# A gate's logits moved from TensorE to GpSimd products and VectorE sums

## The edit

The gate's weights are loaded once, repeated on all 128 partitions, as `wgb` (288 x 4 per partition), at the start of the second layer's attention. For each tile of 128 tokens GpSimd multiplies the normed row, each feature repeated four times, with `wgb` into `gprod` (1152 elements per partition), and VectorE sums `gprod` over the features, with a stride of four elements, into the row's four logits. The products stand in GpSimd's step after the powers for the layer norms, and the sums in VectorE's step after the products with the attention's gate. TensorE's transposes and products for the logits, ScalarE's copies to `hT` and VectorE's copies of the logits are gone, and TensorE's waits for those copies with them.

```diff
@@ -109,7 +109,6 @@
         bup_first = sb("bup_first", [P, MCH])
         bup_all = sb("bup_all", [P, EXPERTS, MCH])
         bup = [sb(f"bup{i}", [P, MCH]) for i in range(2)]
-        wg = sb("wg", [P, 3, EXPERTS])
         stats = [sb(f"stats{k}", [P, 2, 6]) for k in range(2)]
         meanvar = [sb(f"meanvar{k}", [P, 2, 2]) for k in range(2)]
         vareps = [sb(f"vareps{k}", [P, 2]) for k in range(2)]
...
@@ -228,7 +227,6 @@
         ada_at = r.at
         o = [r.take(f"o{t}", [P, D]) for t in range(2)]
         os5 = r.take("os5", [P, 5, BLK], F32R)
-        hT = [r.take(f"hT{t}", [P, 3, P]) for t in range(2)]
         r = Region(rest_at + 3 * 3 * 4 * MB)
         wrawC = r.take("wrawC", [P, HID])
         wraw_at = r.at - 4 * HID
...
@@ -238,6 +236,10 @@
         gelu_hi = [r.take(f"gelu_hi{i}", [P, MB], F32R) for i in range(3)]
         gelu_lo = [r.take(f"gelu_lo{i}", [P, MB], F32R) for i in range(3)]
         assert r.at <= wraw_at
+
+
+        wgb = Region(dn_at[1] + 2 * 2 * 4 * HEADS * SEQ).take("wgb", [P, D, EXPERTS])
+        gprod = [Region(rest_at + 12800).take("gprod0", [P, D, EXPERTS]), Region(wraw_at).take("gprod1", [P, D, EXPERTS])]
...
@@ -273,8 +275,6 @@
         gemm = [ctx.enter_context(nc.psum_tensor(f"gemm{i}", [P, 512], F32)) for i in range(2)]
         tbank = [ctx.enter_context(nc.psum_tensor(f"tbank{i}", [P, 512], F32)) for i in range(2)]
 
-
-        logits_ps = [probT_ps[:, 512 * t + 3 * P:512 * t + 3 * P + EXPERTS] for t in range(2)]
         prefix_ps, count_ps = scores[:, 512:512 + 4 * EXPERTS], scores[:, 544:544 + EXPERTS]
         up_ps = [scores[:, 0:MB], scores[:, MB:2 * MB]]
         down_ps = [probT_ps[:, 0:D], probT_ps[:, 512:512 + D], gemm[0][:, 0:D], gemm[1][:, 0:D]]
...
@@ -388,8 +388,8 @@
             sp.dma_start(X[TAIL:TAIL + 1, XADA + 12:TILES, :].rearrange("p j n -> p (j n)"), b_ada[1].unsqueeze(0)).then_inc(wada_in[2], 16)
 
         def load_wg(sp):
-            sp.dma_start(wg[:, 0:2, :], w_gate[0:2 * P, :].rearrange("(s p) n -> p s n", p=P)).then_inc(wg_in, 16)
-            sp.dma_start(wg[0:TAIL, 2, :], w_gate[2 * P:D, :]).then_inc(wg_in, 16)
+            sp.dma_start(wgb[:, :, :].rearrange("p c e -> p (c e)"),
+                         w_gate.rearrange("c e -> (c e)").unsqueeze(0).to_broadcast([P, D * EXPERTS])).then_inc(wg_in, 16)
 
         def load_bup(sp):
             sp.dma_start(bup_first[:, :], b_up[0].rearrange("(m p) -> p m", p=P),
...
@@ -637,6 +637,8 @@
                         start_sync(sp)
                     mod_load(sp, moda_bc, mod_a[l], 0, moda_in)
                     if l:
+                        load_wg(sp)
+                    if l:
                         for b in range(2):
                             gate_load(sp, l, b)
                         mod_load(sp, modf_bc, mod_f[l], 0, modf_in)
...
@@ -654,7 +656,6 @@
                                 gate_load(sp, 0, b)
                             mod_load(sp, modf_bc, mod_f[0], 0, modf_in)
                         if s == 2:
-                            load_wg(sp)
                             load_bup(sp)
                         if s == 3:
                             sp.wait_ge(ada_mm, 12)
...
@@ -736,6 +737,17 @@
                         ge(pool, (ln_x, ln_h)[k], 2 * L + 2 * b)
                         pool.tensor_tensor(rstd[k][:, :], vareps[k][:, :], mhalf[:, :], ALU.pow).then_inc(ln_rstd[k], 1)
 
+                    def gate_products(b):
+                        landed()
+                        if b == 0:
+                            pool.wait_ge(wg_in, 16)
+                        for t in range(2):
+                            pool.wait_ge(ln_h, 2 * L + 2 * b + t + 1)
+                            ge(pool, lg_sb, 2 * (b - 1) + t + 1)
+                            row = row_tile(b, t)[:, H0:PAYLOAD]
+                            pool.tensor_tensor(gprod[t][:, :, :], row.unsqueeze(2).to_broadcast([P, D, EXPERTS]), wgb[:, :, :],
+                                               ALU.mult).then_inc(lg_mm, 1)
+
                     def scatter(b):
                         pool.wait_ge(pos_done, group_of(b) + 1)
                         pool.wait_ge(wt_done, group_of(b) + 1)
...
@@ -774,6 +786,9 @@
                         b = at(s, ST_LN2)
                         if b is not None:
                             pow_rstd(1, b)
+                        b = at(s, ST_GATE)
+                        if l and b is not None:
+                            gate_products(b)
                         if s >= NB + ST_PV:
                             for b in scattered(s, False):
                                 scatter(b)
...
@@ -867,23 +882,12 @@
                                 act.wait_ge(qk_mm, NQK * (L + b) + n + 1)
                                 act.activation(qkT[q][:, g, :], gemm[n % 2][:, 0:BLK], ACT.Copy).then_inc(qk_sb, 1)
 
-                    def gate_rows(s):
-                        b = at(s, ST_GATE)
-                        if l and b is not None:
-                            for t in range(2):
-                                ge(act, lg_mm, 2 * (b - 1) + t + 1)
-                                act.wait_ge(ht_mm, 2 * b + t + 1)
-                                bank = probT_ps[:, 512 * t:512 * t + 3 * P]
-                                act.activation(hT[t][:, 0:2, :].rearrange("p s k -> p (s k)"), bank[:, 0:2 * P], ACT.Copy).then_inc(ht_sb, 1)
-                                act.activation(hT[t][0:TAIL, 2, :], bank[0:TAIL, 2 * P:3 * P], ACT.Copy).then_inc(ht_sb, 1)
-
                     def body(s):
                         probs(s, 0)
                         probs(s, 1)
                         exps(s, 0)
                         for t in range(2):
                             values(s, t)
-                        gate_rows(s)
                         queries_keys(s, range(0, 2))
                         for t in range(2):
                             attn_high(s, t)
...
@@ -1124,11 +1128,6 @@
                         softmax_shift(s, 1, 1)
                         if 0 in norms:
                             ln1(norms[0])
-                        gate = at(s, ST_GATE)
-                        if l and gate is not None:
-                            for t in range(2):
-                                dve.wait_ge(lg_mm, 2 * gate + t + 1)
-                                dve.tensor_copy(row_tile(gate, t)[:, 0:EXPERTS], logits_ps[t]).then_inc(lg_sb, 1)
                         attn_low(s, 0)
                         attn_low(s, 1)
                         norm_low(s, 0)
...
@@ -1148,6 +1147,12 @@
                                 ge(dve, x_attn, 2 * L + 2 * (b - 1) + t + 1)
                                 dve.wait_ge(pj_mm, 2 * L + 2 * b + t + 1)
                                 dve.tensor_tensor(y[:, t, :], tbank[t][:, 0:D], gate_bc[:, 2 * (b % 2) + t, :], ALU.mult).then_inc(y_gate, 1)
+                        gate = at(s, ST_GATE)
+                        if l and gate is not None:
+                            for t in range(2):
+                                dve.wait_ge(lg_mm, 2 * gate + t + 1)
+                                dve.tensor_reduce(out=row_tile(gate, t)[:, 0:EXPERTS], in_=gprod[t][:, :, :].rearrange("p c e -> p e c"),
+                                                  axis=AX.X, op=ALU.add).then_inc(lg_sb, 1)
                         if routed(s) is not None:
                             rank(routed(s))
...
@@ -1184,8 +1189,6 @@
                         pe.wait_ge(os_one, 2 * (l + 1))
                         pe.wait_ge(h_one, 4)
                         pe.wait_ge(w2_done, 10 * (l + 1))
-                        if l:
-                            pe.wait_ge(wg_in, 32)
 
                     def ada_products(n0):
                         for n in range(n0, n0 + 3):
...
@@ -1226,9 +1229,6 @@
                         b = at(s, ST_LN1)
                         if b is not None:
                             pe.wait_ge(h_lo, 4 * L + 4 * b + 2 * c + 2)
-                        b = at(s, ST_GATE)
-                        if l and b is not None:
-                            pe.wait_ge(lg_sb, 2 * b + c + 1)
 
                     def prob_transposes(s, t):
                         b = at(s, ST_PV)
...
@@ -1301,26 +1301,6 @@
                                                    vbd[i][:, 2 * t + half, n, :], start=True, stop=True)
                             mm.then_inc(pv_mm, 1)
 
-                    def gate_transposes(s):
-                        b = at(s, ST_GATE)
-                        if l and b is not None:
-                            for t in range(2):
-                                pe.wait_ge(ln_h, 2 * L + 2 * b + t + 1)
-                                if at(s, ST_PV) is not None:
-                                    pe.wait_ge(pt_sb, 4 * L + 4 * at(s, ST_PV) + 3 + t)
-                                else:
-                                    free(s - 1, t)
```

(18 more changed lines are left out.)

## The program it belongs to

```python
xn = _modulate(_ln(x), sh_mlp, sc_mlp)
xf = xn.reshape(-1, C)                      # 4096 x 288
gate_logits = xf @ w_gate                   # 288 x 4
topk_logits, topk_idx = jax.lax.top_k(gate_logits, TOP_K)
gates = jax.nn.softmax(topk_logits, axis=-1)
...
moe = jnp.einsum('te,etc->tc', cw, eo).reshape(B, N, C)
return x + g_mlp[:, None, :] * moe
```

## Baseline

| | |
|---|---|
| median of three runs | 1640.35 us (1637.49 to 1640.73) |
| profiled execution | 1638.84 us, span 1636.9 us |
| mean granted TensorE clock | 0.954 |
| busy over the span: TensorE, VectorE, ScalarE, GpSimd | 93%, 63%, 42%, 25% |
| 820 to 900 us (second layer's attention): TensorE busy | 80.00 us, clock 1.00 |
| the same stretch: VectorE, ScalarE, GpSimd busy | 63.67, 47.94, 25.32 us |
| 980 to 1045 us (its last steps): TensorE busy | 49.69 of 65 us, clock 0.68 |
| the same stretch: VectorE, GpSimd busy | 37.21, 24.28 us |

### Its profile

The page is one execution under the profiler, slowest core; times in us unless marked ns, Lnnn a source line. Parts: engine busy times, 40 slices in busy tenths (PEclk is TensorE's granted clock), DMA queues, the critical chain, the costliest instruction groups (busy, mean ns, idle before and its releaser), DMA issues. The chain is left out here.

```text
span 1636.9 us, 37897 instructions
## 1 busy us (share of the span) xinstructions
PE 1517.4 (93%) x15123; PEld 1393.0 (85%) x15123; DVE 1036.2 (63%) x2547; ACT 694.2 (42%) x1678; POOL 402.2 (25%) x439
## 2 busy tenths in 40 slices
PE   7999999984999996999999999369999999999995
PEld 4799999983999995899999998359999999999985
DVE  4478877764767767577877775445555555554543
ACT  4466666643444433566556653023322333322221
POOL 1121111110002003011333333523323333323314
PEclk9999999996999998999999997579999999999998
DMA  7256776777266762123333436268898899887883
GB/s 241 49 157 157 186 189 178 177 212 211 92 222 211 229 225 68 36 74 89 101 96 99 119 104 208 91 246 283 306 297 293 307 335 316 286 267 229 280 270 59
DMA packets 136162, 310.76 MB, mean 190 GB/s; under 512 B 21562, under 2 KB 95529, under 8 KB 130226
## 3 DMA queue, kind: packets, MB, share of 16 engines
q1 hardware_dynamic: 119474, 278.48, 53.8%
q0 software_dynamic: 16512, 29.86, 7.9%
HBM read 233.14 MB, written 80.30 MB: 191 GB/s over the span
## 5 line engine op out<-in xcount | busy, mean ns | idle before, releaser
L318 PE MATMUL scores<-hs,up 128*128 128x512 f32 (+3 forms) x1890 | 424.3, 365 | 3.3 <-DVE hs L1679 3.3
L318 PEld LDWEIGHTS scores<-hs,up 128*128 128x128 f32 (+1 forms) x1890 | 317.5, 192 | 46.7 <-DVE hs L1679 4.3
L1744 DVE CAST gelu_hi<-gel 128x512 fp32r<-128x512 f32 (+1 forms) x270 | 110.1, 408 | 309.0 <-ACT gel L1662 303.6
L1662 ACT ACTIVATE gel<-scores,bup 128x512 f32<-128x512 f32 (+1 forms) x198 | 118.9, 601 | 387.9 <-PE scores L318 387.9
L318 PE MATMUL gemm<-hs,wqk 128*128 128x256 f32 (+1 forms) x1792 | 243.8, 287 | 4.6 <-ACT qkT L868 3.1
L1807 PE MATMUL probT_ps<-dn,gelu_hi 128*128 128x288 f32 x1080 | 231.9, 304 | 8.2 <-DVE y L1702 8.2
L318 PEld LDWEIGHTS gemm<-hs,wqk 128*128 128x128 f32 (+1 forms) x1792 | 222.7, 190 | 8.7 <-ACT qkT L868 4.4
L1807 PEld LDWEIGHTS probT_ps<-dn,gelu_hi 128*128 128x128 f32 x1080 | 179.3, 191 | 22.3 <-issue 11.6
L1746 DVE TENSOR_TENSOR gelu_lo<-gel,gelu_hi 128x512 fp32r<-128x512 f32 (+1 forms) x270 | 166.0, 615 | 9.3
L1807 PE MATMUL probT_ps<-dn,gelu_lo 128*128 128x288 f32 x540 | 159.9, 296 | 0.0
L1807 PE MATMUL gemm<-dn,gelu_hi 128*128 128x288 f32 x756 | 156.3, 296 | 0.0
(11 more groups left out here) (205 smaller groups left out, 2414.1 us busy)
## 6 DMA issues: line engine op xcount, KB each, us to landing
dn<-dn_d SPq DMA_DIRECT2D x22, 2736.0 KB, 12.9
up<-up_d SPq DMA_DIRECT2D x22, 2304.0 KB, 11.2
rows<-blank SPq DMA_DIRECT2D x37, 588.0 KB
moda_bc<-mod_a SPq DMA_DIRECT2D x64, 288.0 KB
modf_bc<-mod_f SPq DMA_DIRECT2D x64, 288.0 KB
up<-upt_d SPq DMA_DIRECT2D x22, 432.0 KB, 11.5
gate_bc<-gate_a SPq DMA_DIRECT2D x64, 144.0 KB, 3.2
up_d<-up SPq DMA_DIRECT2D x8, 1152.0 KB, 5.6
```

What stands on the lines that cost most here:

```text
L318: mm = pe.matmul(dst, stationary(a, rows), moving(b, rows), start=(n == 0), stop=(n == len(PAIRS) - 1))
L1662: act.activation(gel[n % 3][:, cols], up_ps[n % 2][:, cols], ACT.Gelu_apprx_tanh, bias=bias[:, m:m + 1]).then_inc(gelu_sb[l], 1)
L1744: dve.tensor_copy(gelu_hi[n % 3][:, cols], gel[n % 3][:, cols]).then_inc(g_hi[l], 1)
```

## A guess before measuring

VectorE was to bind the second layer's attention, with steps of 22.4 us including contention with GpSimd, and GpSimd the layer's end: 1640 + 10 + 12 = 1662 us, range 1634 to 1690.

## Measured

Slower: a run takes 3.7% more time than it did.

The changed kernel takes 1701.44 us (1699.48 to 1704.07, four runs) against 1640.54 us for the kernel before in the same comparison: a ratio of 1.0373, with a 95% interval of 1.0349 to 1.0396. It is slower by 61 us, far above the forecast 1662 us and its range.

What follows compares the result with a forecast made beforehand.

Steps and rivals of the forecast that it cites:

- the length of VectorE's step: Second layer's attention: a step of 22.4 us against about 21.65 before, costing about 10 us in all over 14 steps.
- What the change takes off TensorE: Second layer's attention: transposes 0.63 and logits' products 1.66 us go, 2.3 us per step, 37 over 16 if nothing else bound.
- The price of the sums: VectorE, per step: two sums over 1152 elements, about 1.3 us each, 2.6 us less two copies of 0.16.
- The price of the products: GpSimd, per step: two products of 1152 elements, 2.7 to 3.2 us each by size, 5.4 us or more.
- The holding: VectorE's writes of htok, held until GpSimd's products end: about 1.5 us per step.
- VectorE's own waits: VectorE, per step: some 1.5 us of waits kept for rstd and ScalarE, giving 21 us with about 19.5 of work.
- The end of the layer: Last steps: products ahead of GpSimd's scatters, 5.4 us each, two or three times, less a cheaper TensorE path: about 12 us.

Runs made afterwards that it cites:

- both mends: The changed kernel with the sums over neighbouring elements and each GpSimd product in 8 pieces of 144 elements, by expert: 1664.66 us, ratio 1.0123.

## Afterwards

### Why the prediction was wrong

The forecast was 1662 us, slower by 22; the measured time is 1701.44, slower by 61. The direction and the engine that would bind were right. The step that failed is the length of VectorE's step: 22.4 us were forecast, which costs about 10 us over the layer, and 25.3 us were measured, which costs 45 over 13 steps. Two of its terms were too small, the sums and the holding (the time by which a VectorE operation is kept waiting by GpSimd).

In what follows a step is the work on one block of 256 tokens in two tiles. `xh` are the rows of the first layer norm and `htok` those of the second, which the gate reads; VectorE writes each in two operations per tile, with two tensors in SBUF as inputs. `y` are VectorE's products with the attention's gate, and rstd is GpSimd's power for a layer norm.

**The main cause.** VectorE became the engine that binds the second layer's attention. Per step it got 4.4 us of sums, less 0.3 for the copies that went, and 2.9 us of holding, about 7 us, where it had some 5.4 us of idle time (it was busy for 225.43 of 300 us before, in steps of 21.9). Its work of 16.5 us, these 7 and the 1.5 us of waits that it kept make 25.0 us, and 13 steps there grew from 21.9 to 25.3 us. The 2.9 us are (1.23 - 0.51) us for each of four writes of `xh`, held by GpSimd's products. TensorE waited 18.4 us of 300 for `xh`.

The two costs are not independent. With the products alone added to the kernel before it took 1651.2 us (+9), with the sums alone 1662.6 us (+20.5), and with both, TensorE's logits kept, 1702.5 us (+58). Nearly all of the 28 us beyond the sum of the parts lie in the steps: 13 of them grew by 4.2 us with the products, by 18.6 with the sums and by 48.6 with both, while the layer's end grew by 8.6, 3.5 and 12.5 us, which simply add. Two things come together. The sums let VectorE fall behind, so that it reaches `xh` when GpSimd is already at its products: with the products alone `xh` took 0.61 us, with both 0.98 and 1.31. And the sums have used up idle time (264.84 of 300 us busy with the sums alone), so that holding is no longer hidden in it. How the 28 us divide between the two was not tried.

The cure shows the same. In the changed kernel with the sums over neighbouring elements and each product in 8 pieces, 13 steps took 286.6 us, against 329.1 with the change and 284.4 before it. That kernel took 1664.7 us. What remains of its loss lies at the layer's end, where the pieces make GpSimd's work longer (68.2 us from the last `y` to the MLP, 49.4 before), and some 9 us lie ahead of the third block, where the cause stays open.

**What the change takes off TensorE, 2.3 us per step.** The forecast said that this would not bring its full 37 us, as VectorE would bind. It brought nothing: the kernel with the new work added and TensorE's logits kept took 1702.5 us, and the one without them 1701.4. Before, TensorE was busy for all of 80 us from 820; with the new work and its logits kept for 75.00, and after the change for 71.00.

**The price of the sums: mis-sized.** "about 1.3 us each" was scaled from a reduction of 512 neighbouring elements in PSUM, which took 0.685 us. With a stride of four elements a sum took 2.24 us, and a pair of them 4.4 us per step, not 2.6. The scaling itself was sound: with the same elements laid out as neighbours the sum took 1.34 us, and the kernel 1673.8 us, 28 us less. The step that failed is to carry a row to another access pattern. The Trainium skill says on its page "SBUF — State Buffer", in the section on the DMA port swizzle, that accesses which cross to a new 16-byte line pay a penalty; here every element lies on a line of its own, and the trace agrees that there is one, 0.9 us in 1152 elements. The same note gives four fp32 elements as how far one can stride for free; a step of exactly four was not free here.

**The price of the products: a little too high.** "2.7 to 3.2 us each" against 2.37.

**The holding: the mechanism right, its place and size wrong.** The prediction took from the ranking's small operations (0.73 against 0.27 us) that GpSimd holds VectorE, and put it at the writes of `htok`, 1.5 us per step. The two figures are of different operations; the one that took 0.73 us takes 0.23 in the changed kernel, where it meets nothing, so the reading stands. But the writes of `htok` were hardly held, with 0.59 and 0.51 us against 0.52 and 0.51 before. It placed the products against VectorE's work by the timeline of the kernel before. But the sums stand ahead of the next step's `xh` on VectorE and shift it, so the products met the writes of `xh`, which lie ahead in VectorE's order, and held two writes in a row, each behind one of the two products: 2.9 us per step on average, 4.0 and 3.5 in the steps around 885 and 913 us. That a whole instruction is waited for is shown by the products in 8 pieces: `xh` went back to 0.59 and 0.67 us and the kernel to 1675.4 us, 26 us less. The Trainium skill states on the page "SBUF — State Buffer", in the section "Who interferes with whom", that VectorE's instructions with two SBUF inputs contend with GpSimd's reads, that reductions on this chip don't, and that the order of issue decides who waits. The traces agree on all three: the held writes have two SBUF inputs; in the kernel with both mends a sum at 1040.75 us took 1.35 us, its usual time, while GpSimd's pieces ran from 1036.96 to 1044.28; and of two pairs of `xh` writes around 885 us the one that started ahead of the products at 884.69 took 0.94 us and the one that started behind took 4.93.

**VectorE's own waits.** "VectorE keeps some 1.5 us of waits per step" is what it kept, about 1.5 us of 25.3 (282.10 of 300 us busy). Work and holding beside it were put at 19.5 and 1.5 us, 21 in all; the trace has nearly 24.

**The end of the layer: near by luck in part.** "about 12 us" against 13 measured from the last `y` to the MLP's start. The prediction gave the whole of it to the products on GpSimd. The products alone lengthened this stretch by 8.6 us, the sums alone by 3.5, and both by 12.5. Products and scatters do stand one behind the other on GpSimd there; this trace of GpSimd's last steps shows it:

```profile
1084.25 4.47 POOL L748 TENSOR_TENSOR gprod<-htok,wgb 128x1152 f32<-128x1152 f32 x2
1088.89 1.08 POOL L758 DMA_INDIRECT rows<-htok,pos  x1 [0.17 <-DVE pos L1051]
...
1104.12 4.42 POOL L748 TENSOR_TENSOR gprod<-htok,wgb 128x1152 f32<-128x1152 f32 x2
1108.73 1.06 POOL L758 DMA_INDIRECT rows<-htok,pos  x1 [0.18 <-issue]
```

A pair of products there took 4.4 to 4.5 us, not the 5.4 of the forecast.

**The clock.** The prediction did not speak of it. With pauses TensorE was granted 0.87 of full speed from 820 to 900 us, where it had 1.00 while it was never idle. In the changed kernel 14 products of the projection of queries and keys took 3.33 us at 892.60 us, at a granted clock of 0.50 (1.2 GHz), and 1.91 us before, at 1.00. It doesn't make the loss, since VectorE was busy for 282.10 of the 300 us from 740, but it may add to it: from 740 to 1040 us VectorE waited for TensorE for 7.5 us in all (5.4 for `y`, 2.1 for scores), against 29.4 before (19.1 for scores, 6.3 for the logits, 2.7 for the values, 1.3 for `y`). How much of the 7.5 us is due to the clock stays open. So does whether the work taken off TensorE would have been worth something at the full clock: with the new work added and TensorE's logits kept, the clock was 0.85 in that stretch.

### What to carry to other kernels

Before work moves from the busiest engine to a second one, add up the second engine's work per step with what will hold it: an engine with 5 us idle in 22 has no room for 4.4 us of sums and 2.9 us of holding. Two costs that are small apart can double together when one shifts an engine's timeline into the other, so the place of a collision is read from the timeline with the new work already put in. If GpSimd must work beside a VectorE that reads two SBUF tensors, short instructions bound each wait, and a reduction should find its elements side by side. Short instructions have a price where GpSimd is on the path: with the products in pieces the layer's end took 68.9 us and not 62.3.

### What was not expected of the hardware

A VectorE reduction of 1152 fp32 elements took 2.24 us with a stride of four elements and 1.34 us over neighbours, so the stride cost 67% more. GpSimd's product hardly minded which operand was repeated in which order: 2.37 us with each feature repeated four times in a row, 2.54 us with the whole row repeated four times. In pieces of 144 elements a product took 0.50 us, 4.0 us per tile and not 2.4; this holds VectorE's turns too. The two engines take turns: of two `xh` writes behind two products each took about 2.5 us, the length of one product. Also tiny operations with one tensor input were held in the last steps: a `tensor_scalar` on two elements (the weights' denominator) took 2.22 us at 1104.17 us, next to a product that began at 1104.12; on four elements it takes 0.17 us elsewhere.

```profile
1104.17 2.22 DVE L1031 TENSOR_SCALAR denom<-odds 128x2 f32<-128x2 f32 x1 [0.44 <-POOL odds L775]
```
